# A two-block gated transformer on eight cores: the second attention started batch by batch, small inverse roots moved to GpSimd

## The chip, the cores and the metric

The kernel runs on the eight cores of one Trainium2 chip. Each core computes two of the sixteen batches, and no core talks to another. The metric is device time in microseconds of the slowest core. A core has TensorE (PE; its weight loads are PEld), VectorE (DVE), ScalarE (ACT), GpSimd (POOL) and SyncE (SP, which here only starts DMAs). Each runs its own instruction list in order; they meet at semaphores.

## The reference, cut to what matters

```python
x = x + tanh(g_xattn[0]) * cross_attention_0(layernorm(x), ctx)      # 16 heads of 8, rope, causal
x = x + tanh(g_ffn[0])   * moe_0(layernorm(x))                       # 4 experts, top 2, hidden 512, silu(up) * gate
# second attention: queries, keys and values from the rows of x, more keys and values from ctx
latents = layer_norm(layernorm(x), ln_l_w, ln_l_b)                   # 256 rows a batch
c       = layer_norm(ctx, ln_x_w, ln_x_b)                            # 64 rows a batch
q, (k, v) = latents @ Wq, concat(c, latents) @ Wkv                   # 8 heads of 64, 320 keys
q, k = l2norm(q) * q_scale, l2norm(k) * k_scale
out = softmax(8 * q @ k.T + mask) @ v
x = x + tanh(g_xattn[1]) * layer_norm(out @ Wo, ln_o_w, ln_o_b)
x = x + tanh(g_ffn[1])   * moe_1(layernorm(x))                       # 1 shared and 8 routed experts, top 4, hidden 341
```

All of it is float32. A product of two float32 matrices is made from three matmuls of parts: `hi` is the value rounded to the matmul's own format, `lo` is what is left over, and hi·hi + hi·lo + lo·hi are accumulated.

## The kernel before, in words

A core holds 2 batches of 256 rows, in four tiles of 128 rows (tiles 0 and 1 are batch 0). There are four stages, each written engine by engine.

**Pass A**, the first attention (`pass_a` on each engine). DVE takes row statistics and forms inverse roots in `rsqrt` (line 1063), a guess by integer arithmetic and two refinements: nine dependent instructions on DVE, each waiting for the one before (`link`). POOL meanwhile makes the causal mask `mneg` (lines 486 to 493), which PE loads into PSUM (line 557) ahead of the transposes of the normed rows (line 562). ACT rounds the expert weights as their DMAs land (`w0_hi_part`, line 847; two units ahead of the attention, three between the exponentials, the rest behind), and POOL forms their low halves (`lo_part`, line 454): twelve units, `W0_EARLY`, from the time that the queries are ready, three more once the rows of the next stage are made. The stage ends with four dummy matmuls on PE (`keep_clock_up`, line 539, two instructions each), the statistics and root of all four tiles on DVE, and the normed rows.

**Expert layer L0** (`ffn`), 16 hidden units of 128. PE turns the normed rows (line 681), forms the router's logits and runs, unit by unit, six up matmuls (line 664) and three down matmuls (line 673). ACT applies silu and rounds the product `h`, DVE multiplies, POOL forms `h_lo` (line 467). PE waits for the gates after the third unit and then turns them (line 692). Beside it ACT and POOL split the weights of the second attention and part of those of L1. At the end ACT copies the output to `acc`, PE turns it (line 713) and DVE adds it to `x` (line 1266).

**Pass C**, the second attention. `c_context` forms the keys and values of the context (6 matmuls); three dummy matmuls follow on PE. DVE takes statistics and roots of all four tiles, PE turns them, ACT makes `kv_hi` and `lat32`, DVE `kv_lo`. Then a list of work items is walked in the same order by every engine:

```python
START = [("p", "q", 0), ("p", "q", 1), ("p", "k", 0), ("p", "k", 1), ("tq", 0, 0), ("tq", 0, 2),
         ("p", "v", 0), ("p", "v", 1), ("p", "k", 2), ("p", "k", 3), ("tc", 0, 0), ("tk", 0, 0), ("tk", 0, 2)]
RAMP = [("p", "q", 2), ("p", "q", 3)]
```

`("p", "q", 0)` projects tile 0 to queries (three matmuls, line 728); ACT copies it, squares it (line 976), and DVE sums the squares of each head (line 1280). `tq`, `tk` and `tc` turn queries, keys and context keys, four transposes each (lines 752 and 743). `c_norms` runs `rsqrt` on the sums and scales the keys (line 1292). The items use banks 5 and 6 in turn.

Eight **slots** follow, one for each batch and pair of heads. Slot m turns the probabilities of m (12 transposes, line 780), forms the scores of m + 2 (two pairs, `t` = 0 and 1, line 765) and the values of m (12 matmuls, line 796). All scores use banks 0 and 1, so a pair waits until DVE has masked the pair before (line 1314). ACT takes the exponentials (line 1001), DVE the reciprocals of their sums, POOL scales (`p_normed`, line 475). `BESIDE_SLOT` places the rest of batch 1's work in slots 0 and 1 and batch 0's output projection in slot 4. Behind the slots come the other output projection (line 736), eight dummy matmuls on PE (two instructions each), and, on DVE, statistics, root, residual, statistics, root and normed rows for L1.

**Expert layer L1**, 24 units, is built like L0; its end goes out by two DMAs, one for each batch.

Of the kernel before, what the change touches and what calls it, by code (L numbers as in the profile page):

```python
# [24 lines left out]
P = 128  # L25
# [104 lines left out]
W0_EARLY, W0_NEXT, W1_IN_L0 = 12, 3, 5  # L130
# [80 lines left out]
def build(nc, ins, out):  # L211
    ctx = ExitStack()
    ds = bass.ds
    with ctx:
# [20 lines left out]
        warm = sb("warm", [P, 1])  # L235
# [18 lines left out]
        acc = sb("acc", [P, TOK], scope=scope_b)  # L254
# [4 lines left out]
        gT = sb("gT", [P, TOK], F32R, scope=scope_b)  # L259
        w0_raw, w0_lo, w0_hi = split_weights("w0", L0.cols, scope_b)  # L260
# [26 lines left out]
        key_row = sb("key_row", [P, NB, KEYS], scope=scope_c)  # L287
# [11 lines left out]
        ocT = sb("ocT", [P, NB, 4, NT], scope=scope_c)  # L299
        yn = sb("yn", [P, 2, P], scope=scope_c)  # L300
# [22 lines left out]
        def wide(ap, n):  # L323
# [13 lines left out]
        rw_ready, gate_ready, own = sem("rw_ready"), sem("gate_ready"), sem("dve_own")  # L337

# [8 lines left out]
        c_csq, c_cn, c_ct, c_c32, c_chi, c_clo, c_kvc, c_kc, c_vc = (sem(n) for n in (  # L347
            "c_ctx_squares", "c_ctx_rows", "c_ctx_turned", "c_ctx32", "c_ctx_hi", "c_ctx_lo", "c_ctx_products", "c_ctx_keys",
            "c_ctx_values"))
        c_setup, c_xn, c_t, c_lat32, c_hi, c_lo, c_proj, c_qk, c_sq, c_ss, c_v, c_rq, c_kcn, c_kn, c_turned, c_tq, c_tk = (  # L350
            sem(n) for n in (
                "c_setup", "c_rows", "c_rows_turned", "c_lat32", "c_kv_hi", "c_kv_lo", "c_projected", "c_qk_read",
                "c_squares", "c_sums", "c_values_read", "c_norms", "c_ctx_keys_normed", "c_keys_normed", "c_qk_turned", "c_qT", "c_kT"))
        c_s, c_sm, c_nb, c_exp, c_rd, c_pn, c_pt, c_p0, c_p1, c_p2, c_pv, c_o, c_y, c_yd, c_x = (sem(n) for n in (
            "c_scores", "c_masked", "c_bias", "c_exp", "c_sum_reciprocals", "c_p_normed", "c_p_turned", "c_pT0",
            "c_pT1", "c_pT2", "c_pv", "c_oT", "c_y", "c_y_read", "c_x"))

        class FfnSems:
            def __init__(self, L):
# [11 lines left out]
        G_BANKS = (5, X_BANK)  # L371

# [4 lines left out]
        START = [("p", "q", 0), ("p", "q", 1), ("p", "k", 0), ("p", "k", 1), ("tq", 0, 0), ("tq", 0, 2),  # L377
                 ("p", "v", 0), ("p", "v", 1), ("p", "k", 2), ("p", "k", 3), ("tc", 0, 0), ("tk", 0, 0), ("tk", 0, 2)]
        RAMP = [("p", "q", 2), ("p", "q", 3)]

        BESIDE_SLOT = {0: ([], [("tq", 1, 0), ("tq", 1, 2)]),
                       1: ([("p", "v", 2), ("p", "v", 3)], [("tk", 1, 0), ("tk", 1, 2)]),
                       4: ([], [("o", 0, 0)])}
        END = [("o", 1, 0)]
        WORK = START + RAMP + [w for both in BESIDE_SLOT.values() for part in both for w in part] + END
# [4 lines left out]
        PROJECTED = [w for w in WORK if w[0] == "p"]  # L390

# [8 lines left out]
        def bank_of(w):  # L400
            return bank[5 + WORK.index(w) % 2]

# [7 lines left out]
        PT_BANKS = (2, 3, 7)  # L410

        MIDDLE_BY_ACT = SLOTS - 2

        def beside(m):
            return BESIDE_SLOT.get(m, ([], []))

# [34 lines left out]
        def _(pool):  # L451
# [4 lines left out]

            def w1_lo_part(u):
                pool.wait_ge(w1_hi_made, u + 1)
                lo_part(w1_raw, w1_hi, w1_lo, L1.at(u), L1.unit_cols(u)).then_inc(w1_lo_made, 1)
# [25 lines left out]

            pool.wait_ge(first_loaded, 16)
            pool.tensor_copy(barred[:, :], pad).then_inc(pool_own, 1)
            pool.wait_ge(pool_own, 1)
            pool.tensor_tensor(barred[:, :], barred[:, :], C("barred"), ALU.add).then_inc(pool_own, 1)
            pool.wait_ge(pool_own, 2)  # L490
# [6 lines left out]
            pool.wait_ge(pool_own, 4)  # L497
# [5 lines left out]
            for u in range(W0_EARLY):  # L503
                if u == 6:
                    pool.dma_start(sel[:, :], ins["sel"]).then_inc(sel_loaded, 16)
                    pool.wait_ge(c_chi, 1)
                    pool.tensor_tensor(ctx_lo[:, :], ctx32[:, :], ctx_hi[:, :].bitcast(F32), ALU.subtract)\
                        .then_inc(c_clo, 1)
                w0_lo_part(u)
            pool.wait_ge(S_OF[L0.name].rows, 1)  # L510
# [7 lines left out]
            for u in range(L0.units):  # L518
# [3 lines left out]
            rest = list(range(W1_IN_L0, L1.units))  # L522

            pool.wait_ge(c_rq, 1)
            keys = kc32[:, :].rearrange("p (h c) -> p h c", h=H1)
            pool.tensor_tensor(keys, keys, rqb[:, 1, 0:H1].unsqueeze(2).to_broadcast([P, H1, C1]), ALU.mult)\
                .then_inc(c_kcn, 1)
            for m in range(SLOTS):
                for t in range(2):
                    p_normed(m, t)  # L530
                for u in rest[m * len(rest) // SLOTS:(m + 1) * len(rest) // SLOTS]:
                    w1_lo_part(u)
            for u in range(L1.units):
                h_low(L1, u)
# [3 lines left out]
        def _(pe):  # L538
# [86 lines left out]
            def c_context():  # L625

                pe.wait_ge(wa_lo_made, len(WA_PIECES))
                for to, w0 in ((bank[1], INNER), (bank[2], 2 * INNER)):
                    for q, (xt, wt) in enumerate(((ctx_hi, wa_hi), (ctx_hi, wa_lo), (ctx_lo, wa_hi))):
                        mm = pe.matmul(to[:, :], xt[:, :], wt[:, w0:w0 + INNER], start=(q == 0), stop=(q == 2))  # L630
                    mm.then_inc(c_kvc, 1)

            def ffn(L, w_hi, w_lo, split_done):
# [77 lines left out]
                pe.wait_ge(S.y_read, 1)  # L711
                for t in range(TILES):
                    mm = pe.transpose(bank[X_BANK][:, t * P:(t + 1) * P], acc[:, t * P:(t + 1) * P], eye[:, :])
                mm.then_inc(S.y_turned, 1)

            def c_work(w):

                n, to = WORK.index(w), bank_of(w)
                if n >= 2:
                    pe.wait_ge(*read_of(WORK[n - 2]))  # L720
                if w[0] == "p":
                    _, kind, t = w
# [21 lines left out]
                else:  # L744
                    if w[0] == "tq":
                        pe.wait_ge(c_qk, QK_TILES.index(("p", "q", 2 * b + 1)) + 1)
                    else:
                        pe.wait_ge(c_kn, b + 1)
# [7 lines left out]
            def c_scores(m, t):  # L756
# [4 lines left out]
                if m + t > 0:  # L761
                    pe.wait_ge(c_sm, 4 * m + 2 * t)
                for half in range(2):
                    part = slice(64 * half, 64 * half + 64)
                    pe.matmul(bank[half][:, 0:KEYS], qcT[part, b, g, t * P:(t + 1) * P], kcT[part, b, g, :],  # L765
                              start=True, stop=True).then_inc(c_s, 1)

            def c_turn_p(m, kt):
# [4 lines left out]
                if m > 0:  # L773
                    pe.wait_ge((c_p0, c_p1, c_p2)[kt], m)
                at = kt * P if kt < 2 or b == 0 else KEYS - P
# [24 lines left out]

            def pass_c():
                pe.wait_ge(c_xn, 1)
                for t in range(TILES):
                    mm = pe.transpose(bank[7][:, t * P:(t + 1) * P], xn[:, t, :], eye[:, :])
                mm.then_inc(c_t, 1)
                keep_clock_up(1)
                pe.wait_ge(c_hi, 1)
                for w in START:
# [3 lines left out]
                for t in range(2):  # L812
                    c_work(RAMP[t])
                    c_scores(1, t)
                for m in range(SLOTS):
                    first, second = beside(m)
                    for w in first:
                        c_work(w)
                    if m + AHEAD < SLOTS:
# [5 lines left out]
                    if m + AHEAD < SLOTS:  # L825
                        c_scores(m + AHEAD, 1)
                    c_values(m)
                for w in END:
# [7 lines left out]
            c_context()  # L836
            keep_clock_up(3)
# [6 lines left out]
        def _(act):  # L844
# [12 lines left out]
            def pass_a():  # L857
# [13 lines left out]
                hi_early = W0_UNITS  # L871
# [29 lines left out]

            def c_context_in():
                act.wait_ge(c_kvc, 1)
                act.copy(kc32[:, :], bank[1][:, :])
                act.activation(sq[:, 1, :], bank[1][:, :], ACT.Square).then_inc(c_csq, 1)
                act.wait_ge(c_kvc, 2)
                act.copy(vc32[:, :], bank[2][:, :]).then_inc(c_vc, 1)

            def ffn(L):
# [41 lines left out]
                if L is L0:  # L951

                    act.activation(warm[:, :], tg[:, 0:1], ACT.Exp)
                act.wait_ge(S.down, L.units)
                act.copy(acc[:, :], bank[Y_BANK][:, :]).then_inc(S.y_read, 1)

            def c_inputs():
                act.wait_ge(c_t, 1)
                for to, done in ((kv_hi, c_hi), (lat32, c_lat32)):
                    act.activation(to[:, :], bank[7][:, :], ACT.Identity, scale=col("ln_l_w"),  # L960
                                   bias=col("ln_l_b")).then_inc(done, 1)

            def c_work(w):

                from_ = bank_of(w)
                if w[0] == "p":
# [5 lines left out]
                    n = QK_TILES.index(w)  # L972
                    act.copy((q32 if kind == "q" else k32)[:, t, :], from_[:, :]).then_inc(c_qk, 1)
                    if n >= 1:
                        act.wait_ge(c_ss, n)
                    act.activation(sq[:, n % 2, :], from_[:, :], ACT.Square).then_inc(c_sq, 1)  # L976
# [47 lines left out]
            def pass_c():  # L1024
                c_context_in()
                c_inputs()
                act.wait_ge(c_setup, 1)
                for w in START:
                    c_work(w)
                c_exps(0, 0)  # L1030
                c_exps(0, 1)
                for t in range(2):
                    c_work(RAMP[t])
                    c_exps(1, t)
                for m in range(SLOTS):
                    first, second = beside(m)
# [3 lines left out]
                    if m + AHEAD < SLOTS:  # L1040
# [3 lines left out]
                    if m + AHEAD < SLOTS:  # L1044
                        c_exps(m + AHEAD, 1)
                    c_o_in(m)

# [7 lines left out]
        def _(dve):  # L1055
# [8 lines left out]
            def rsqrt(v, n, mul=1.0, add=LN_EPS, least=None, buf=rs, at=0):  # L1064

                a, y, s = (buf[:, k, at:at + n] for k in range(3))
                if least is None:
# [368 lines left out]
```

## Time and profile before

| | us |
|---|---|
| three runs: median (lowest to highest) | 229.19 (227.98 to 230.11) |
| the profiled execution, its own time | 227.81 |
| its span on the slowest core, core 5 (the eight cores: 222.9 to 226.0) | 226.0 |
| busy on core 5: PE, DVE, ACT, POOL | 191.4, 143.3, 129.4, 120.6 |

Busy time says little by itself: PE is busy 85% of the span, but the dummy matmuls count as busy, and a matmul at half clock counts double. The chain that ended last is 54% PE, 18% DVE, 11% ACT, 6% POOL: between the two expert layers, where PE leads, it changes engine every microsecond or so. Stages on core 5: pass A to 31, L0 to 76, pass C to 161, L1 to the end.

### The profile page before, as it was taken

Reading aid. Unit: us, or ns where it says so; the run is one execution under the profiler, and the core shown is the slowest. Engines: PE = TensorE matmul, PEld = TensorE weight load, DVE = VectorE, ACT = ScalarE, POOL = GpSimd, SP = SyncE. Lnnn points to the kernel's source line nnn. Section 1 sums busy time; section 2 is a strip of 40 time slices with the busy share of each in tenths; the row PEclk is TensorE's granted clock in tenths of the full one; section 3 lists DMA queues with packets and bytes.
Section 4 is the critical chain, followed back from the end, with each engine's and each line's share of the span. In section 5 each row is a group of like instructions: output and inputs, shape, how many; then the busy total and the mean of one; then the engine's idle time right before and its main releaser. Section 6 shows DMA issues by size and latency. Waiting matters only on the chain.

```text
span 226.0 us, 3054 instructions; the slowest of 8 cores (222.9 to 226.0 us)
## 1 busy us (share of the span) xinstructions
PE 191.4 (85%) x929; PEld 134.1 (59%) x929; DVE 143.3 (63%) x410; ACT 129.4 (57%) x277; POOL 120.6 (53%) x129
## 2 busy tenths in 40 slices
PE   0789959999998676877988999679979999999982
PEld 0548538868885433534654575445457788888851
DVE  1766744585666284947696756787577656657541
ACT  3139244898884537869669876640146554554531
POOL 0249950878679500207949998920004856565560
PEclk9999975899999999998899999999999999999996
DMA  5899999300000000000000000000000000000001
GB/s 115 221 250 327 332 320 338 112 0 0 3 0 1 0 1 0 3 0 1 0 0 3 0 0 4 0 0 0 3 0 0 0 1 4 0 0 0 0 0 46
DMA packets 4993, 11.80 MB, mean 52 GB/s; under 512 B 497, under 2 KB 2290, under 8 KB 4850
## 3 DMA queue, kind: packets, MB, share of 16 engines
q1 hardware_dynamic: 4258, 10.07, 14.5%
q0 software_dynamic: 144, 1.18, 1.6%
q10 hardware_dynamic: 576, 0.38, 0.8%
q8 instruction: 7, 0.11, 0.2%
q14 instruction: 8, 0.07, 0.1%
HBM read 11.36 MB, written 0.26 MB: 51 GB/s over the span
## 4 chain that ended last, share of the span: by engine, by line
PE 54%; DVE 18%; ACT 11%; POOL 6%; issue 6%; DMA 2%; POOLq 1%; ACTq 0%; DVEq 0%
PE bank L664 22%; PE bank L673 9%; DVE sc L1314 4%; POOL h_lo L467 3%; ACT sc L1001 3%; PE bank L796 2%; PE bank L780 2%; PE bank L765 2%; DMA first<-in_first 2%; PE bank L728 2%; PE bank L736 2%; PE bank L706 2%; DVE small L1318 1%; POOL sc L475 1%; ACT sq L976 1%
## 5 line engine op out<-in xcount | busy, mean ns | idle before, releaser
L467 POOL TENSOR_TENSOR h_lo<-h,h_hi 128x512 fp32r<-128x512 f32 (+1 forms) x40 | 51.3, 1293 | 48.0 <-ACT h_hi L926 47.9
L454 POOL TENSOR_TENSOR w_lo<-w_raw,w_hi 128x384 fp32r<-128x384 f32 (+1 forms) x40 | 39.1, 999 | 11.5 <-DVE g L1224 6.7
L1238 DVE TENSOR_TENSOR h<-act_t,bank 128x512 f32<-128x512 f32 (+1 forms) x38 | 26.1, 687 | 25.4 <-ACT act_t L917 25.3
L917 ACT ACTIVATE act_t<-bank 128x512 f32<-128x512 f32 (+1 forms) x40 | 23.8, 598 | 27.5 <-PE bank L664 27.4
L664 PE MATMUL bank<-xs_hi,w_hi 128*128 128x512 f32 (+1 forms) x80 | 33.2, 415 | 1.5 <-ACT act_t L917 1.2
L664 PE MATMUL bank<-xs_hi,w_lo 128*128 128x512 f32 (+1 forms) x80 | 32.6, 408 | 0.0
L664 PE MATMUL bank<-xs_lo,w_hi 128*128 128x512 f32 (+1 forms) x80 | 32.3, 408 | 0.0
L475 POOL TENSOR_TENSOR sc<-sc,small 128x320 f32<-128x320 f32 x32 | 22.3, 720 | 12.9 <-DVE small L1325 12.3
L1249 DVE TENSOR_TENSOR h<-h,bank 128x512 f32<-128x512 f32 (+1 forms) x38 | 25.8, 686 | 3.3
L926 ACT CAST h_hi<-h 128x512 fp32r<-128x512 f32 (+1 forms) x40 | 24.3, 614 | 4.1 <-DVE h L1238 2.2
L1001 ACT ACTIVATE sc<-sc,small,rqb 128x320 f32<-128x320 f32 x32 | 20.6, 647 | 8.1 <-DVE small L1318 8.0
L673 PE MATMUL bank<-h_lo,w_hi 128*128 128x512 f32 (+1 forms) x40 | 16.5, 412 | 3.9 <-POOL h_lo L467 3.9
L664 PEld LDWEIGHTS bank<-xs_hi,w_hi 128*128 128x128 f32 (+1 forms) x80 | 15.8, 197 | 6.5 <-ACT act_t L917 1.6
L1314 DVE CUSTOM_DVE_ANT_0 sc<-bank,key_row 128x320 f32<-128x320 f32 x32 | 14.3, 485 | 6.8 <-PE bank L765 6.8
L847 ACT CAST w_hi<-w_raw 128x384 fp32r<-128x384 f32 (+1 forms) x40 | 18.2, 511 | 0.0
L664 PEld LDWEIGHTS bank<-xs_hi,w_lo 128*128 128x128 f32 (+1 forms) x80 | 15.8, 197 | 3.4
L664 PEld LDWEIGHTS bank<-xs_lo,w_hi 128*128 128x128 f32 (+1 forms) x80 | 15.5, 197 | 3.5
L673 PE MATMUL bank<-h_hi,w_hi 128*128 128x512 f32 (+1 forms) x40 | 15.8, 395 | 0.0
L673 PE MATMUL bank<-h_hi,w_lo 128*128 128x512 f32 (+1 forms) x40 | 15.7, 393 | 0.0
L765 PE MATMUL bank<-kcT,qcT 64*128 64x320 f32 x64 | 12.9, 477 | 3.0 <-DVE small L1314 2.9
L780 PE MATMUL bank<-eye,sc 128*128 128x128 f32 (+1 forms) x96 | 13.5, 296 | 0.3 <-POOL sc L475 0.3
L780 PEld LDWEIGHTS bank<-eye,sc 128*128 128x128 f32 (+1 forms) x96 | 11.2, 146 | 3.9 <-issue 3.0
(216 smaller groups left out, 323.4 us busy)
## 6 DMA issues: line engine op xcount, KB each, us to landing
w_raw<-in_w SPq DMA_DIRECT2D x7, 576.0 KB, 18.4
w_raw<-in_w SPq DMA_DIRECT2D x8, 384.0 KB, 8.4
sel<-in_sel POOLq DMA_DIRECT2D x1, 1152.0 KB, 12.0
wa_raw<-in_wa SPq DMA_DIRECT2D x2, 384.0 KB, 9.9
w_raw<-in_w SPq DMA_DIRECT2D x1, 573.0 KB, 23.1
x_res<-in_x SPq DMA_DIRECT2D x2, 128.0 KB, 5.9
wA<-in_wA SPq DMA_DIRECT2D x1, 256.0 KB, 4.7
wo<-in_wo SPq DMA_DIRECT2D x1, 256.0 KB, 9.4
```

The costliest lines, as they stand in the source:

```text
L454: return pool.tensor_tensor(lo[:, at:at + width], raw[:, at:at + width], hi[:, at:at + width].bitcast(F32), ALU.subtract)
L467: pool.tensor_tensor(h_lo[0:w, u % HS_BUFS, :], h32[0:w, u % H_BUFS, :], h_hi[0:w, u % HS_BUFS, :].bitcast(F32), ALU.subtract).then_inc(S. ...
L475: ins_ = pool.tensor_tensor(p, p, smalls[m % 3][:, 3, it:it + 1].to_broadcast([P, KEYS]), ALU.mult)
L664: mm = pe.matmul(to[0:w, :], wt[:, at:at + w], xt[:, :], start=(q == 0), stop=(q == 2))
L673: mm = pe.matmul(bank[Y_BANK][:, :], wt[0:w, at:at + P], ht[0:w, u % HS_BUFS, :], start=(u == 0 and q == 0), stop=(u == L.units - 1 and q ...
L780: mm = pe.transpose(bank[PT_BANKS[kt]][0:r, to:to + P], sc[:, m % 3, it, at:at + r], eye[:, :])
L917: act.activation(act_t[0:w, u % 2, :], bank[A_BANKS[u % 2]][0:w, :], ACT.Silu).then_inc(S.silu, 1)
L926: act.copy(h_hi[0:w, u % HS_BUFS, :], h32[0:w, u % H_BUFS, :]).then_inc(S.hi, 1)
L1001: ins_ = act.activation(s_, s_, ACT.Exp, scale=rqb[:, 1, at:at + 1], bias=small[:, 1, it:it + 1], accum_out=small[:, 2, it:it + 1])
L1238: ins_ = dve.tensor_tensor(h, a, b, ALU.mult)
L1249: dve.tensor_tensor(h, h, bank[G_BANKS[p % 2]][0:w, :], ALU.mult).then_inc(S.gated, 1)
L1314: dve.tensor_tensor_reduce(sc[:, m % 3, it, :], bank[half][:, 0:KEYS], key_row[:, b, :], 1.0, NEG, ALU.add, ALU.max, small[:, 0, it:it + 1 ...
```

## The change: what it does

- **Roots.** Six `rsqrt` calls of 2 to 4 columns go to POOL (`inverse_root`: one instruction that scales and adds, one that raises to the power -0.5), and so does the root of the context keys' sums, 8 columns, which leaves `c_norms(0)`. DVE gives the variances (`r_given`) and waits for the result (`r_made`). The first stands ahead of the mask on POOL. Three calls stay on DVE: the norms of q and k (32 columns), `c_add(0)`, and the rows of batch 0 before L1.
- **Weights.** ACT rounds four units of L0's weights early, not two; POOL makes 11 low halves early and 4 after the rows. Five more low halves of L1's weights move from the slots to the start of pass C (`W1_IN_START`), three before and two after the norms.
- **Between L0 and pass C.** The two context products stand ahead of L0's last two down units; `acc`, its transposes, the residual, statistics, roots and normed rows go batch by batch; DVE's set-up and the context's sum move ahead of the residual; three dummy matmuls become four, and one in the ramp shrinks to half.
- **Order of pass C.** Batch 0 begins alone: keys first, squares before copies, keys scaled out of PSUM by halves. Batch 1's rows are turned and rounded beside it, and its projections go to slots 0, 1 and 3. The first three pairs of scores get banks of their own. In slots 2 and 3 the scores come after the values.

```diff
-W0_EARLY, W0_NEXT, W1_IN_L0 = 12, 3, 5
+W0_EARLY, W0_NEXT, W1_IN_L0, W1_IN_START = 11, 4, 5, 5
...
+        START = [("p", "k", 0), ("p", "k", 1), ("p", "q", 0), ("p", "q", 1), ("tq", 0, 0), ("tc", 0, 0), ("tq", 0, 2),
+                 ("p", "v", 0), ("tk", 0, 0), ("tk", 0, 2)]
+        START_BANK = dict(zip(START, (5, 2, 6, 4, 6, 1, 4, 6, 0, 5)))
+        RAMP = [("p", "v", 1)]
+        BESIDE_SLOT = {0: ([], [("p", "k", 2), ("p", "k", 3)], []),
+                       1: ([], [("p", "q", 2), ("p", "q", 3)], [("tq", 1, 0), ("tq", 1, 2)]),
+                       2: ([], [], [("tk", 1, 0)]),
+                       3: ([], [("tk", 1, 2), ("p", "v", 2), ("p", "v", 3)], []),
+                       4: ([], [("o", 0, 0)], [])}
+        LATE_SCORES = (2, 3)
...
+        SCORE_BANKS = {(m, t): {(0, 1): (2, 7), (1, 0): (4, 3)}.get((m, t), (0, 1)) for m in range(SLOTS) for t in range(2)}
...
+            def inverse_root(to, v, n, own_count, mul=1.0, add=LN_EPS, least=None):
+                if least is None:
+                    ins_ = pool.tensor_scalar(to, v, mul, add, ALU.mult, ALU.add)
...
+                ins_.then_inc(pool_own, 1)
+                pool.wait_ge(pool_own, own_count)
+                return pool.tensor_tensor(to, to, minus_half[:, 0:1].to_broadcast([P, n]), ALU.pow)
...
+            pool.wait_ge(r_given, 1)
+            inverse_root(rs[:, 1, 1:4], mv[:, 1:4, 1], 3, 2).then_inc(r_made, 1)
             pool.wait_ge(first_loaded, 16)
             pool.tensor_copy(barred[:, :], pad).then_inc(pool_own, 1)
...
+            pool.wait_ge(c_lo, 1)
+            for u in range(W1_IN_L0, W1_IN_L0 + W1_IN_START):
+                if u == W1_IN_L0 + 3:
+                    pool.wait_ge(c_rq, 1)
+                w1_lo_part(u)
...
                     if L.down_slot(v) >= L.units:
+                        if L is L0 and v >= L.units - 2:
+                            c_context(v - L.units + 2)
                         down(v)
...
+                    if m in LATE_SCORES:
+                        c_scores(m + AHEAD, 0)
+                        c_scores(m + AHEAD, 1)
...
-            c_context()
-            keep_clock_up(3)
+            keep_clock_up(4, to=1)
             pass_c()
             keep_clock_up(8)
...
-                hi_early = W0_UNITS
+                hi_early = 2 * W0_UNITS
...
-                r = rsqrt(mv[:, :, 1], TILES)
+                row_stats((1, 3), given=True)
+                r = root_made(TILES, 0, 2)
```

## Rows read from the trace of the kernel before

**Rows 1.** Timeline, 0 to 13 us: start, length (us), engine, line, operation, count, [idle, releaser].
```profile
6.43 0.31 DVE L1119 BATCH_NORM_AGGREGATE mv<-stat 128x2 f32<-128x6 f32 x3
...
6.47 0.24 POOL L487 CAST barred<-first 128x64 f32<-128x64 uint8 x1 [6.02 <-DMA first<-in_first]
...
8.16 1.19 PE L557 MATMUL bank<-mneg,eye_r 128*128 128x256 f32 x4 [0.93 <-POOL eye_r L493]
```

**Rows 2.** Timeline, the end of pass A.
```profile
22.41 5.76 POOL L454 TENSOR_TENSOR w_lo<-w_raw,w_hi 128x384 fp32r<-128x384 f32 x6
...
24.86 3.60 PE L542 MATMUL bank<-wA,eye 128*128 128x512 f32 x8
...
26.38 1.82 DVE L1068 TENSOR_SCALAR rs<-mv 128x4 f32<-128x4 f32 x1
...
31.15 1.09 PE L681 MATMUL bank<-eye,xn 128*128 128x128 f32 x4 [2.69 <-ACT xn L898]
```

**Rows 3.** Groups by line: operation, shapes, count | busy us, mean ns | idle before.
```profile
L499 POOL TENSOR_TENSOR rw_r<-later,rw_r 128x4 fp32r<-128x4 f32 x1 | 0.2, 203 | 0.1
...
L1080 DVE TENSOR_TENSOR rs<-rs 128x2 f32<-128x2 f32 x4 | 0.6, 161 | 0.1
...
L526 POOL TENSOR_TENSOR kc<-kc,rqb 128x512 f32<-128x512 f32 x1 | 1.5, 1496 | 16.7 <-DVEq L1299 16.7
```

**Rows 4.** PE by windows: stretch, length, busy (instructions), granted clock, DMA share, GB/s.
```profile
28.50:31.10 2.60, 0.00 (x0) 0.90 0.98 304
31.10:33.00 1.90, 1.85 (x7) 0.50 0.96 320
```

**Rows 5.** Timeline, gates turned in L0: on core 5, then rows and gates on core 4.
```profile
41.72 0.60 PE L692 MATMUL bank<-eye,g 128*128 128x128 f32 x4
...
31.23 0.63 PE L681 MATMUL bank<-eye,xn 128*128 128x128 f32 x4 [2.95 <-ACT xn L898]
39.07 0.60 PE L692 MATMUL bank<-eye,g 128*128 128x128 f32 x4
```

**Rows 6.** Timeline, from the end of L0 to the first keys and queries.
```profile
75.71 0.49 PE L673 MATMUL bank<-h_lo,w_hi 128*128 128x512 f32 x1 [1.22 <-POOL h_lo L467]
...
77.58 0.76 DVE L1266 TENSOR_TENSOR x_res<-bank,x_res 128x256 f32<-128x256 f32 x2 [4.78 <-PE bank L713]
...
78.78 2.74 PE L542 MATMUL bank<-wo,eye 128*128 128x512 f32 x6
82.65 0.66 PE L804 MATMUL bank<-eye,xn 128*128 128x128 f32 x4 [1.13 <-DVE xn L1100]
...
85.57 0.50 PE L728 MATMUL bank<-wa_hi,kv_lo 128*128 128x512 f32 x1 [0.67 <-DVE kv_lo L1371]
```

**Rows 7.** Timeline, the norms, the first masked scores, the first turned probabilities.
```profile
91.12 0.18 DVE L1070 TENSOR_SCALAR rqb<-ss 128x40 f32<-128x40 f32 x1
...
92.96 0.20 DVE L1081 SCALAR_TENSOR_TENSOR rqb<-rqb 128x40 f32<-128x40 f32 x1
...
97.98 0.49 DVE L1314 CUSTOM_DVE_ANT_0 sc<-bank,key_row 128x320 f32<-128x320 f32 x1 [1.45 <-PE bank L765]
...
105.78 2.82 PE L780 MATMUL bank<-eye,sc 128*128 128x128 f32 x12 [0.33 <-POOL sc L475]
```

**Rows 8.** All engines by windows, slots 0 to 4: PE, PEld, DVE, ACT, POOL, clock.
```profile
105.78:138.11 32.33, 29.91 (x198) 19.18 (x198) 22.37 (x78) 24.03 (x63) 28.04 (x36) 0.95 0.00 1
```

**Rows 9.** Groups by line, from 85 to 152 us.
```profile
L1280 DVE TENSOR_REDUCE ss<-sq 128x8 f32<-128x512 f32 x8 | 5.3, 681 | 2.8 <-ACT sq L976 2.8
```

**Rows 10.** PE by windows, the projections alone (line 728).
```profile
85.00:116.00 31.00, 10.16 (x34) 0.94 0.00 1
```

**Rows 11.** Timeline, the end of pass C.
```profile
154.05 7.03 PE L542 MATMUL bank<-wo,eye 128*128 128x512 f32 x16
...
161.25 0.66 PE L681 MATMUL bank<-eye,xn 128*128 128x128 f32 x4 [0.17 <-DVE xn L1100]
```

**Rows 12.** Timeline, the end of L1.
```profile
222.78 0.76 DVE L1266 TENSOR_TENSOR x_res<-bank,x_res 128x256 f32<-128x256 f32 x2 [4.46 <-PE bank L713]
```

More of the change, by code:

```diff
@@ L390, in build @@
         PROJECTED = [w for w in WORK if w[0] == "p"]
+        KEPT = [w for w in QK_TILES if w not in START[:2]]
         def read_of(w):
@@ L400, in bank_of @@
         def bank_of(w):
-            return bank[5 + WORK.index(w) % 2]
+            return bank[START_BANK[w] if w in START else 5 + REST.index(w) % 2]
         def sum_at(kind, t):
@@ L811, in pass_c @@
                 c_scores(0, 1)
-                for t in range(2):
-                    c_work(RAMP[t])
-                    c_scores(1, t)
+                for w in RAMP:
+                    c_work(w)
+                c_scores(1, 0)
+                c_scores(1, 1)
                 for m in range(SLOTS):
-                    first, second = beside(m)
+                    first, second, third = beside(m)
                     for w in first:
                         c_work(w)
-                    if m + AHEAD < SLOTS:
+                    if m + AHEAD < SLOTS and m not in LATE_SCORES:
                         c_scores(m + AHEAD, 0)
@@ L1043, in pass_c @@
                         c_work(w)
-                    if m + AHEAD < SLOTS:
+                    if m + AHEAD < SLOTS and m not in LATE_SCORES:
                         c_exps(m + AHEAD, 1)
                     c_o_in(m)
+                    for w in third:
+                        c_work(w)
+                    if m in LATE_SCORES:
+                        c_exps(m + AHEAD, 0)
+                        c_exps(m + AHEAD, 1)
             pass_a()
@@ L1387, in pass_c @@
                 for m in range(SLOTS):
-                    first, second = beside(m)
-                    for w in first:
-                        c_work(w)
+                    first, second, third = beside(m)
+                    if m in LATE_SCORES:
+                        c_p_in(m)
                     if m + AHEAD < SLOTS:
                         c_masked(m + AHEAD, 0)
-                    if m < MIDDLE_BY_ACT:
+                    if m < MIDDLE_BY_ACT and m not in LATE_SCORES:
                         c_p_in(m)
-                    for w in second:
-                        c_work(w)
                     if m + AHEAD < SLOTS:
@@ L1399, in pass_c @@
                         c_reciprocals(m + AHEAD, 0)
-                    if m == 0:
+                    for w in first + second + third:
+                        c_work(w)
+                    if m == 1:
                         c_norms(1)
@@ L1415, in _ @@
             ffn(L1)
+            for b in range(NB):
+                residual(L1, b)
 PER_CORE = ("x", "ctx_1024", "mask_BxS2_bf0", "mask_BxS2_bk0")
```

330 lines of the change are left out of this document (214 added, 116 removed).

## The prediction

> **What bounds the kernel now.** I read the chain that ended last, then the timeline around each change of stage, then the granted clock by windows, on the slowest core and on a core beside it. Inside the two expert layers PE leads and the change leaves them alone. What it touches are three stretches in which one engine waits for the next.
>
> *Pass A.* DVE has the variances at 6.74; POOL starts the mask at 6.47, and PE cannot start the mask's matmuls before 8.16 [rows 1]. At the end of the stage the first instruction of DVE's root takes 1.82 us, until POOL's run of low halves ends at 28.17, though such an instruction takes 0.16 elsewhere; the dummy matmuls end at 28.46, and PE then waits 2.69 us for normed rows [rows 2, 3]. In that gap the granted clock falls from 1.0 to 0.50, which is 1.2 GHz instead of 2.4, and it is there all through the next window [rows 4]. On core 5 the gates are turned 10.57 us after the rows (31.15 to 41.72); on core 4, after a gap of 2.95 us but without a fall, 7.84 us (31.23 to 39.07) [rows 2, 5].
>
> *The way into pass C.* PE's last product of L0 starts at 75.71, the rows are turned at 82.65, the first low part of the latents is used at 85.57, the first scores are masked at 97.98, and the first probabilities are turned at 105.78 [rows 6, 7]. These 30 us are a latency chain over four engines. Slots 0 to 4 then take 32.33 us, of which PE is busy 29.91 [rows 8].
>
> *The way out.* the 16 dummy instructions run from 154.05 to 161.08, and PE turns the rows of L1 at 161.25, having waited 0.17 us for DVE [rows 11]. The chain of roots on DVE and PE's dummies end together.
>
> **Part by part.** *The price of a root on POOL.* No row shows a power. POOL's two-input instruction on 4 columns takes 0.203 us, its dearest one on 512 columns here 1.50 [rows 3]. I take 0.20, by the row of the same shape, and keep 1.50 for the range; below 0.20 it can hardly go. A root is then two instructions with hand-overs, about 0.65 us against nine on DVE. The Trainium skill (GPSIMD Engine Reference, section 8, Key points) speaks against this move: for elementwise work VectorE is about twice as fast. The rows show 0.203 against 0.161; by the rule the four instructions of the two roots in pass A would cost about 0.5 us more in all, and the forecast would be 225.9.
>
> *The first root* stands ahead of the mask on POOL. It starts at 6.78 and leaves POOL at 7.3, so the mask comes 0.8 us later, and PE, which takes the mask first, turns the queries 0.8 us later although they are ready earlier. **This is a loss of 0.8 us**, and the rest of the attention moves with it. ACT's two early casts fall into its wait for the context's mean.
>
> *The root before L0.* With the casts earlier, POOL forms its 11 early halves without the holes that it had: by count (its start moved by 0.8, 11 halves of 0.96, a DMA start, a copy's low half) it ends at about 26. The variances come at 27.2, the root at 27.75, ACT's rows at 28.9. PE's dummies now end at 28.46 + 0.8 = 29.3. So the rows are turned at about 29.35 instead of 31.15: **-1.8 us**, and next in line are PE's own dummies.
>
> *The clock in L0.* No gap is left in front of the rows, so I expect L0 to start at full clock, as on core 4: 10.57 - 7.84 = **-2.7 us** on the slowest core. Bounds: 0, if something else makes the clock fall, and 2.7.
>
> *L0 to pass C.* The six context matmuls fill PE's waits for the last `h_lo` (the last of them 1.22 us [rows 6]) and delay nothing. DVE's set-up and context sum go into 4.78 us of DVE's idle time [rows 6]; where they overlap POOL's last halves they may be held as the root in rows 2 was, by up to 0.5 us. The residual of batch 0 is ready at 77.2 to 77.7, its root at 79.4, its rows at about 80.4. But PE's four dummies (eight instructions; six take 2.74 [rows 6]) run until 80.8, so the rows are turned there: 1.9 us earlier. Half as wide, `kv_hi` and `kv_lo` follow faster: first low part used at 82.5, **3.1 us earlier**.
>
> *The ramp.* The norms of batch 0 wait for four sums of 0.68 each [rows 9] behind four squares; I get 86.7, and with nine instructions (2.05 from 91.12 to 93.16 [rows 7]) 88.75, against 93.16. Keys scaled by halves, turned, scored: first masked scores at 91.95, **6.0 us earlier**. The three pairs with banks of their own save two waits; then scores (2, 0) wait for the masking of (1, 1), which stands on DVE behind the reciprocals, so PE is idle from about 95.0 to 98.0. First probabilities turned at 98.7, **7.1 us earlier**.
>
> *The slots take most of that back.* Moved into them are four projections (34 matmuls take 10.16 us, so 0.90 each [rows 10]: 3.6 us of PE), with their copies, squares and sums; the norms of batch 1 go from slot 0 to slot 1. Walking the lists in order, I get slots 0 to 4 of 6.25, 6.7, 9.55, 9.5 and 6.4 us, together 38.4 against 32.33 [rows 8]. Slots 2 and 3 are long for two reasons. In slot 1 DVE has the sums, the norms and the scaled keys to do, and the copy that the values of slot 2 need comes only behind them: PE idle from 113.15 to 116.1. And in slots 2 and 3 both pairs of late scores use banks 0 and 1, so PE stands while DVE masks the first pair, twice 0.6 to 0.75 us, and again 0.6 for the next slot's pair; a value projection waits 0.85 for its bank. Net at the start of slot 5: 7.1 - 6.1 = **-1.0 us**.
>
> *The clock in pass C.* The walk has two PE gaps of about 3.0 us, as long as those of rows 2 and 5, after which core 5's clock fell and core 4's did not. Each can cost from 0 to the 2.7 us seen there; in the slots ACT and DVE cover part. I take 1.2 for each, a little under half, on the slowest core: **+2.4 us**, bounds 0 and 5.4.
>
> *The five low halves moved on POOL* stand where POOL had nothing to do, and the root of the context keys is off the chain; both nothing. If the cover went, five halves of 0.96 would stand before the first scaled probabilities.
>
> *The way out.* Two roots of nine instructions (0.161 each [rows 3], 1.8 us with hand-overs) become 0.65 each and save 2.3 us of DVE's chain, but the 16 dummies are unchanged and start at the same point behind the last projection. Rows can be turned 0.17 us earlier [rows 11]: **-0.15 us**; the rest is hidden. *The end of L1:* `acc` by halves lets the second batch's residual end about 0.5 us sooner than 223.54 [rows 12]: **-0.5 us**.
>
> **Sum.** -1.8 - 2.7 - 1.0 + 2.4 - 0.15 - 0.5 = -3.75 us, against the profiled execution's own 227.81: 224.1. That execution stands 1.38 below the median of the runs; on the median's footing, 225.4.
>
> **Rivals.** *The ramp's gain is kept* (chance 0.19). If DVE and ACT interleave better than my walk, the slots grow only by the 3.6 us of moved PE work: 7.1 - 3.6 = 3.5 instead of 1.0; with no fall of the clock in pass C: 225.4 - 2.5 - 2.4 = 220.5. For it: PE was busy 29.91 of 32.33 us, so it is not far from full. Against it: DVE's order in slot 1.
>
> *The clock falls elsewhere instead* (0.24). If it falls in both new gaps as long as on core 5 in L0, 225.4 + 3.0 = 228.4; if it still falls at L0's start, which the slowest of eight cores would show, 225.4 + 2.7 = 228.1. For it: gaps of this length are in the new order by its own waits. Against it: core 4 kept its clock, and 2.7 is the longest fall of the two cores. No change that can be told.
>
> *The power is dear* (0.12), the one on the other side. If POOL's power costs p more than 0.20, the first root delays the mask by p and the second adds p: 2p - 0.25 at L0's start. Into pass C the roots of the context and of batch 0 stand in a row on POOL, 2p - 0.4 beyond PE's dummies; on the way out 2p - 2.15 beyond them. It decides from p = 1.1, where the gain of 3.8 is gone; from p = 1.5 the kernel is slower by over 1%; at p = 2.0, a power of 2.2 us, 225.4 + 3.75 + 3.6 + 1.85 = 234.6. For it: nothing in the trace bounds a power function on POOL. Against it: every POOL instruction on few columns takes 0.2 us.
>
> That the change does not do what it says is no case of its own: every wait that I walked is in the diff.
>
> **Numbers.** Forecast 0.45, gain kept 0.19, clock elsewhere 0.24, dear power 0.12. About 1% (2.3 us) is what can be told from no change: faster is below 226.9. Faster takes the forecast but for 0.02, and the kept gain: 0.62. Same takes the clock and that 0.02: 0.26. Slower is the dear power, 0.12. The range goes from 221.5, most of the kept gain, to 229.5, which takes in both clock cases and a power of about 1.5 us.
>
> **What would show it.** Right: PE's rows of L0 turned near 29.4 with no idle time before them and a clock of 1.0; the mask's matmuls about 0.8 us later than before; the first probabilities turned about 23 us after L0's last product instead of 30; slots 2 and 3 over 9 us; dummies up to the rows of L1. Wrong: POOL's power over 0.5 us; a clock of 0.50 behind 29 us on all cores; slots 0 to 4 near 34 us, or near 42.

## The result, and the profile after

The changed kernel takes **232.73 us** (median of four runs, 232.46 to 233.24) against 229.37 for the kernel before on the same chip: a ratio of **1.016, 95% interval 1.010 to 1.021**. It is slower by some 3.4 us; 225.4 was forecast. In the profiled execution core 2 is the slowest, with a span of 230.6 us. Times below are medians that leave out runs in a slower state, in which a die's cores show a lower granted clock: for the kernel with the late scores set apart that is 220.9 us, and 221.4 with its one such run of 240.0.

The early part and the way into pass C went about as forecast. Timeline of PE and DVE on core 2 of the changed kernel (start, length, engine, line, operation, count, [idle, releaser]):

```profile
30.31 0.63 PE L725 MATMUL bank<-eye,xn 128*128 128x128 f32 x4 [0.68 <-ACT xn L981]
...
72.11 0.49 PE L717 MATMUL bank<-h_lo,w_hi 128*128 128x512 f32 x1 [0.54 <-POOL h_lo L489]
...
78.03 0.66 PE L872 MATMUL bank<-eye,xn 128*128 128x128 f32 x4 [0.82 <-DVE xn L1215]
...
80.16 0.63 PE L883 MATMUL bank<-wa_hi,kv_lo 128*128 128x512 f32 x2
...
89.11 0.49 DVE L1457 CUSTOM_DVE_ANT_0 sc<-bank,key_row 128x320 f32<-128x320 f32 x1 [1.73 <-PE bank L826]
...
94.90 0.81 PE L826 MATMUL bank<-kcT,qcT 64*128 64x320 f32 x4 [2.96 <-DVE small L1457]
95.64 2.72 PE L843 MATMUL bank<-eye,sc 128*128 128x128 f32 x12
```

From the last product of L0 to the first turned probabilities it is now 95.64 - 72.11 = 23.5 us, where [rows 6, 7] have 30.1. With L0 at full clock that makes the slots start at 95.64 instead of 105.78. Nearly everything is lost behind that, in slots 2 to 4:

```profile
103.19 1.53 PE L843 MATMUL bank<-eye,sc 128*128 128x128 f32 x12
...
109.32 1.47 PE L843 MATMUL bank<-eye,sc 128*128 128x128 f32 x12
114.11 1.97 PE L859 MATMUL bank<-pcT,v 128*64 128x256 f32 x8 [3.33 <-DVE pcT L1475]
...
119.00 1.44 PE L826 MATMUL bank<-kcT,qcT 64*128 64x320 f32 x4 [0.82 <-issue]
121.61 1.44 PE L826 MATMUL bank<-kcT,qcT 64*128 64x320 f32 x4 [1.17 <-DVE small L1457]
122.98 2.82 PE L843 MATMUL bank<-eye,sc 128*128 128x128 f32 x12
...
131.94 0.81 PE L826 MATMUL bank<-kcT,qcT 64*128 64x320 f32 x4 [1.20 <-DVE small L1457]
133.91 1.44 PE L826 MATMUL bank<-kcT,qcT 64*128 64x320 f32 x4 [1.17 <-DVE small L1457]
135.28 2.82 PE L843 MATMUL bank<-eye,sc 128*128 128x128 f32 x12
...
143.93 1.53 PE L843 MATMUL bank<-eye,sc 128*128 128x128 f32 x12
```

Each `eye,sc` row with twelve instructions begins a slot, so, from 95.64 on, slots 0 to 4 take 7.55, 6.13, 13.66, 12.30 and 8.65 us (forecast: 6.25, 6.7, 9.55, 9.5 and 6.4). The same twelve transposes last 1.53 us in slot 1 and 2.82 in slots 3 and 4. The windows say why (length, busy us of PE, PEld, DVE, ACT and POOL with instructions, granted clock, DMA share, GB/s):

```profile
30.30:38.10 7.80, 6.48 (x32) 4.92 (x33) 4.69 (x20) 5.45 (x9) 4.15 (x5) 1.00 0.96 317
95.64:143.93 48.29, 40.53 (x212) 26.15 (x210) 21.95 (x80) 28.04 (x71) 24.71 (x32) 0.75 0.00 1
95.80:99.20 3.40, 3.40 (x15) 3.07 (x15) 2.10 (x7) 2.21 (x7) 3.40 (x6) 0.50 0.00 0
112.50:126.00 13.50, 9.89 (x38) 5.78 (x39) 4.01 (x15) 4.14 (x11) 4.83 (x7) 0.51 0.00 1
133.00:140.00 7.00, 6.09 (x26) 5.25 (x27) 3.32 (x13) 4.21 (x12) 4.70 (x6) 0.52 0.00 0
```

L0 starts at a clock of 1.0 on all eight cores; [rows 4] had 0.50. In pass C of core 2 the clock is at its lower level, 1.2 GHz, three times: for 3.4 us in slot 0, behind the wait of 2.96 us, for 13.6 us from 112.9 on, and again for 7 from 133.3 on, where [rows 8] have 0.95 over all five slots. All eight cores show the first fall. Seven show the long one, beginning between 112 and 115 us and ending between 124 and 128; core 5, the fastest, has 0.50 there only from about 119 to 123. Slots 0 to 4 take 42.3 us on core 5 and 45.4 to 48.3 on the others.

### The profile page after: what moved, and what is told of

It reads as the page before. It is cut to its first block, busy times and chain, and to the rows that moved or that the text cites. A ratio compares the mean times of both kernels' runs of the same rounds, so it can differ in the third digit from the quotient of the medians.

```text
span 230.6 us, 3053 instructions; the slowest of 8 cores (225.8 to 230.6 us)
## 1 busy us (share of the span) xinstructions
PE 192.2 (83%) x933; PEld 136.1 (59%) x933; DVE 132.6 (57%) x368; ACT 128.9 (56%) x280; POOL 129.2 (56%) x144
## 4 chain that ended last, share of the span: by engine, by line
PE 60%; DVE 14%; ACT 9%; POOL 8%; issue 5%; DMA 2%; POOLq 1%; ACTq 0%; DVEq 0%
PE bank L708 20%; PE bank L717 9%; PE bank L826 5%; PE bank L843 4%; PE bank L859 4%; DVE sc L1457 3%; POOL h_lo L489 3%; PE bank L586 3%; PE bank L783 2%; ACT sc L1092 2%; DMA ctxr<-in_ctx 2%; PE bank L792 2%; PE bank L750 2%; POOL w_lo L466 1%; DVE ss L1413 1%
## 5 line engine op out<-in xcount | busy, mean ns | idle before, releaser
L489 POOL TENSOR_TENSOR h_lo<-h,h_hi 128x512 fp32r<-128x512 f32 (+1 forms) x40 | 51.4, 1293 | 36.4 <-ACT h_hi L1002 36.3
L497 POOL TENSOR_TENSOR sc<-sc,small 128x320 f32<-128x320 f32 x32 | 23.3, 750 | 28.3 <-DVE small L1468 27.6
L708 PE MATMUL bank<-xs_hi,w_hi 128*128 128x512 f32 (+1 forms) x80 | 32.0, 401 | 2.8 <-ACT act_t L993 2.2
L708 PE MATMUL bank<-xs_hi,w_lo 128*128 128x512 f32 (+1 forms) x80 | 31.5, 393 | 0.0
L708 PE MATMUL bank<-xs_lo,w_hi 128*128 128x512 f32 (+1 forms) x80 | 31.3, 395 | 0.0
L826 PE MATMUL bank<-kcT,qcT 64*128 64x320 f32 x64 | 14.3, 534 | 7.6 <-DVE small L1457 6.5
L708 PEld LDWEIGHTS bank<-xs_hi,w_hi 128*128 128x128 f32 (+1 forms) x80 | 15.0, 188 | 7.8 <-ACT act_t L993 3.1
L708 PEld LDWEIGHTS bank<-xs_hi,w_lo 128*128 128x128 f32 (+1 forms) x80 | 15.0, 188 | 3.3
L708 PEld LDWEIGHTS bank<-xs_lo,w_hi 128*128 128x128 f32 (+1 forms) x80 | 14.9, 188 | 3.3
L843 PE MATMUL bank<-eye,sc 128*128 128x128 f32 (+1 forms) x96 | 16.0, 330 | 0.0
L843 PEld LDWEIGHTS bank<-eye,sc 128*128 128x128 f32 (+1 forms) x96 | 13.3, 164 | 4.0 <-issue 3.4
```

The costliest lines, as they stand in the source:

```text
L489: pool.tensor_tensor(h_lo[0:w, u % HS_BUFS, :], h32[0:w, u % H_BUFS, :], h_hi[0:w, u % HS_BUFS, :].bitcast(F32), ALU.subtract).then_inc(S. ...
L497: ins_ = pool.tensor_tensor(p, p, smalls[m % 3][:, 3, it:it + 1].to_broadcast([P, KEYS]), ALU.mult)
L708: mm = pe.matmul(to[0:w, :], wt[:, at:at + w], xt[:, :], start=(q == 0), stop=(q == 2))
L826: pe.matmul(bank[SCORE_BANKS[m, t][half]][:, 0:KEYS], qcT[part, b, g, t * P:(t + 1) * P], kcT[part, b, g, :], start=True, stop=True).then_ ...
L843: mm = pe.transpose(bank[PT_BANKS[kt]][0:r, to:to + P], sc[:, m % 3, it, at:at + r], eye[:, :])
```

## The experiments

Two theories stood at the start. **A:** the loss is TensorE's clock, which falls in the waits that the new order opens. **B:** the loss is these waits themselves, and slow matmuls only fill them. Ratios are against the kernel before on the same chip; the changed kernel stands at 1.016.

**Fill the waits with dummies.** Late pairs are the scores (4, 0) to (5, 1), which slots 2 and 3 now form behind their values, and with them the first pair of slot 4, (6, 0): each goes through banks 0 and 1 shortly behind the one before.

```
+ before scores (2, 0): 3 dummies into the next item's bank; before values (2): 3
+ before the scores (4, 1), (5, 1) and (6, 0): 1 each; before (4, 0): a half
```

> The changed kernel with dummy matmuls of 0.43 to 2.6 us placed on PE where it waits in slots 0 to 4 of pass C (three before the scores of slot 2, three before the values of slot 2, one or a half before each late pair of scores); nothing else. Theory A, the loss is TensorE's clock: the windows from 95 to 140 us show a granted clock near 1.0, slots 0 to 4 shrink from 47 to 48 us to about 41 on every core, the time falls from 232.7 to about 225.5. Theory B, the loss is the waits themselves (the norms on DVE in slot 1, the late scores through two banks): the slow matmuls were only filling waits, slots 0 to 4 stay over 45 us, the time is 231 or more.

Measured: 228.5 us, ratio 1.001 [0.996, 1.006]. Windows of core 0:

```profile
94.10:135.32 41.22, 37.70 (x227) 21.89 (x225) 22.40 (x80) 27.71 (x71) 24.74 (x32) 1.00 0.00 1
112.50:126.00 13.50, 11.36 (x64) 5.79 (x60) 3.77 (x16) 6.79 (x16) 4.75 (x7) 1.00 0.00 0
```

More work on PE made the five slots shorter: 41.2 us on seven cores, none of which falls there, against 45.4 to 48.3 (42.3 on core 5). For the slots A holds; the time lies between the two forecasts. The median fell by less than the slots, and the profiled execution shows why: core 1 still fell from 124 to 131 and ended at 226.3, three more cores fell behind the slots, between 144 and 155, and ended at 223.6 to 225.4, and the four without a fall in pass C ended at 222.0 to 223.0. Even with the waits filled the kernel is only level with the one before.

**The middle copy of slot 2 ahead of the scaled keys.**

```
  m == 1:  c_norms(1); c_reciprocals(3, 1)
+          c_p_in(2)
           scaled_keys(1)
```

> The changed kernel with DVE's copy of the middle turned probabilities of slot 2 moved ahead of the scaled keys of batch 1 (1.80 us); nothing else. Theory A (clock): PE's wait before the values of slot 2 falls from 3.3 to about 1.6 us, the clock falls later or not at all behind it, slot 2 loses 1.8 us and up to 4 more: 227 to 230.5. Theory B (waits): the keys are late by the 0.7 of the copy and the late scores follow them, so at most 1.8 us come back and likely about 1: 231 to 232.

Measured: 231.0 us, 1.011 [1.003, 1.018], which the intervals don't tell from the changed kernel's 1.016. PE on core 0, then two of its windows:

```profile
107.82 1.47 PE L843 MATMUL bank<-eye,sc 128*128 128x128 f32 x12
110.90 1.08 PE L859 MATMUL bank<-pcT,v 128*64 128x256 f32 x8 [1.61 <-DVE pcT L1475]
...
116.24 0.81 PE L826 MATMUL bank<-kcT,qcT 64*128 64x320 f32 x4 [1.17 <-DVE small L1457]
116.98 1.53 PE L843 MATMUL bank<-eye,sc 128*128 128x128 f32 x12
```

```profile
112.50:126.00 13.50, 8.43 (x54) 4.99 (x54) 4.23 (x19) 6.94 (x17) 5.75 (x7) 1.00 0.01 1
128.00:132.00 4.00, 4.00 (x22) 3.56 (x21) 2.23 (x7) 2.68 (x7) 3.86 (x6) 0.60 0.00 0
```

The wait before the values falls from 3.33 to 1.61 us and slot 2 from 13.66 to 9.16, on the five cores on which the clock now stays up to 128 at least. On three it falls at 113 to 117, and cores 0 and 4 fall from 146 to 157 instead, so the time of the slowest core gains little. The size of the effect in the slot is A's, the time is B's.

**Dummies in that one wait alone.**

```
+ m == 2: 3 dummies before c_values(2), nothing else
```

> The changed kernel with three dummies (2.6 us) in one place alone, before the values of slot 2, where PE waits 3.3 us for DVE. If that wait is what makes the clock fall from 112.5 on, the 13 us of 0.50 behind it go on most cores, slots 2 and 3 lose about 5 of their 26 us there, the fall at 94 to 97 stays, and the time is 227 to 229. If the run of 1.2 us waits for the late scores suffices by itself, the clock falls a few us later instead, behind 115 to 120, and the time is 230 to 232.

Measured: 230.4 us, 1.011 [1.004, 1.019]. PE on core 0:

```profile
110.14 2.84 PE L586 MATMUL bank<-wo,eye 128*128 128x512 f32 x6
113.63 1.08 PE L859 MATMUL bank<-pcT,v 128*64 128x256 f32 x8 [0.66 <-issue]
...
118.68 0.81 PE L826 MATMUL bank<-kcT,qcT 64*128 64x320 f32 x4 [1.17 <-DVE small L1465]
119.42 2.67 PE L843 MATMUL bank<-eye,sc 128*128 128x128 f32 x12
```

The fall at 112.5 is gone on all eight cores, so the 3.3 us wait did start it. But six cores fall at 118 to 120, behind the waits for the late scores, and all eight at 129 to 132: the second reading of the expectation. Without the 3.3 us wait the late ones still bring the clock down, for 3.4 us each time (6.8 once, on core 1) instead of 10 to 14.

**Late scores set apart** (late_apart), with the dummies of slots 0 and 2 kept:

```
  slot 2: turns, (dummies), values, tk(1, 0), scores (4, 0)
  slot 3: turns, scores (4, 1), v2, v3, scores (5, 0), tk(1, 2), values, scores (5, 1)
  slot 4: turns, scores (6, 0), o(0), scores (6, 1), values      # ACT and DVE follow
```

> fill_gaps with the late scores set apart: the pairs (4, 0), (4, 1), (5, 0), (5, 1), (6, 0) still share two banks, but PE turns probabilities, projects or forms values between one pair and the next; the dummies between them are gone, those before the scores of slot 2 and the values of slot 2 stay. If the rest of the miss (41.2 us for slots 0 to 4 at full clock against the 38.4 forecast) is PE standing 1.2 us for each pair's masking, and 1.6 for a bank behind ACT, slots 0 to 4 take 38 to 39 us where the clock stays at 1.0, and the time is about 226. If those waits only hide the softmax chain of slots 4 and 5 on ACT, DVE and POOL, PE waits for the scaled probabilities instead, slots 0 to 4 stay above 40.5 and the time at 228.

Measured: **220.9 us, 0.971** [0.962, 0.980]. Core 0, PE in slot 3 and the window of slots 0 to 4:

```profile
116.91 1.53 PE L843 MATMUL bank<-eye,sc 128*128 128x128 f32 x12
118.37 0.81 PE L826 MATMUL bank<-kcT,qcT 64*128 64x320 f32 x4
...
120.70 0.81 PE L826 MATMUL bank<-kcT,qcT 64*128 64x320 f32 x4
121.44 0.66 PE L808 MATMUL bank<-eye,k 128*128 128x128 f32 x4
122.02 1.08 PE L859 MATMUL bank<-pcT,v 128*64 128x256 f32 x8
...
124.36 1.53 PE L843 MATMUL bank<-eye,sc 128*128 128x128 f32 x12
```

```profile
95.50:131.82 36.32, 34.66 (x220) 21.07 (x218) 22.42 (x80) 27.26 (x71) 24.82 (x32) 1.00 0.00 1
```

At most 0.4 us of waiting is left before a pair of scores, slot 3 is 7.45 us instead of 11.5 in the kernel with all waits filled, and the five slots 36.3 instead of 41.2. So the late waits, with the one of 1.6 us for a bank behind ACT, cost 4.9 us at full clock, where the forecast's 38.4 had room for 2.1, and all eight cores keep the clock through pass C. The dummies did not make the 11.5: with the copy first and none of them, slot 3 takes 11.50 on the four cores on which the clock holds through it.

**The same order without dummies (order_only).**

> The changed kernel with the late scores set apart as in late_apart and no dummies added. If the late scores' waits were worth the 5 us that late_apart's slots 0 to 4 lost against fill_gaps (36.3 against 41.2 at full clock), they go here too; what stays over late_apart's 221.4 is the clock behind the two gaps of 3 us: 1.3 us for the one at 94, as no_fill showed, and 0 to 3 for the one at 111: 222.7 to 225.7. If without the dummies the clock falls as long as in the changed kernel, slots 2 to 4 stay over 27 us and the time is over 228.

Measured: 227.7 us, 0.999 [0.995, 1.003], above the expected range. PE on core 0 and a window:

```profile
112.95 1.98 PE L859 MATMUL bank<-pcT,v 128*64 128x256 f32 x8 [3.33 <-DVE pcT L1499]
...
119.22 2.83 PE L843 MATMUL bank<-eye,sc 128*128 128x128 f32 x12
```

```profile
112.50:122.00 9.50, 8.22 (x34) 4.70 (x34) 2.12 (x7) 2.52 (x7) 2.24 (x3) 0.50 0.00 0
```

With the 3.33 us wait back, the fall at 112 to 115 is back on every core, 7 to 10 us long, although no late pair waits more than 0.8 us behind it now, and the five slots take 39.5 to 41.5 us against the 36.3 with dummies. What I had not expected is a second fall on all eight cores, beginning at 148 to 151, which stretches the dummies of the way out (o(1) to the rows of L1 takes 10.4 us on core 0, 8.7 in late_apart). The order of slots 5 to 7 is the same in both kernels; why only one falls there is not settled.

**The early part alone, on the kernel before (early_only); then with the first root left on DVE (early_root1_dve).**

```
  before:  W0_EARLY, W0_NEXT = 11, 4; hi_early = 2 * W0_UNITS; roots 1 and 2 by inverse_root on POOL
- second kernel:  r = root_made(3, 1, 1)
+                 r = rsqrt(mv[:, 1:4, 1], 3, at=1, buf=rs)
```

> The kernel before with the early part of the change alone: 11 and 4 early low halves instead of 12 and 3, four early casts on ACT, the first two roots on POOL by a power; pass C and the way out as before. If the early part is the gain that the changed kernel's trace shows (rows of L0 turned near 30, no fall of the clock behind them, gates turned near 38 on every core instead of 38.9 to 41.7), the time is about 226.5, some 2.8 us under the kernel before. If the gain is eaten before the end (a fall of the clock that moves to a later stage, the 1.6 us by which the mask is late), within 1 us of the kernel before.

> As early_only, but the first root is left on DVE with its nine instructions, so that POOL starts with the mask again. If the power's 0.85 us delays the mask matmuls and these lead pass A, they start near 8.2 instead of 9.8 us, the rows of L0 are turned about 1.2 us earlier than in early_only, and the time is about 225.3. If DVE's queue is what leads, the rows stay near 30 and the time is that of early_only.

Measured: 225.1 us, **0.986** [0.979, 0.992], and 224.6 us, **0.983** [0.977, 0.990]. The early part is worth about 3 us (1.8 to 4.8 by the interval), as expected; rows of L0 to gates takes 7.82 to 7.86 us on every core of both. Leaving the first root on DVE is better by 0.5 in the median, within the intervals. In its trace the mask's matmuls start 2.2 to 2.7 us behind the first product on five cores but 3.9 to 4.2 on three. On those three the first product itself comes about a microsecond earlier: by the span's start the mask's matmuls begin at 7.8 to 8.7 us on all eight cores, against 8.6 to 9.5 in early_only and 7.6 to 8.5 in the kernel before. So most of the delay of the mask is avoided.

**All in one** (all_in_one): late_apart, copy first, first root on DVE, 12 dummies instead of 16 on the way out, one and a half calls of dummies before the values of slot 2 instead of three. **No fill:** the same without any dummies in the slots.

```
- keep_clock_up(8)            # ahead of L1, both kernels
+ keep_clock_up(6)
- fill(...)                   # slots 0 and 2, no fill only
```

> late_apart with the first root back on DVE, the middle copy of slot 2 ahead of the scaled keys (and one and a half dummies there instead of three), and 12 dummy instructions instead of 16 on the way out. By the pieces: late_apart's time less 0.5 to 1.2 (mask earlier), less 1.3 to 1.8 (copy), less 1.7 (four dummies; the rows of L1 were ready 1.7 us before the dummies ended): 222 to 223. If the rows of L1 come later than the shorter run of dummies, the last term is smaller; if the clock falls in pass C all the same, 225 or more.

> all_in_one without any of the dummies in slots 0 and 2. If the order alone, with its shorter gaps, keeps the clock, the time is that of all_in_one within 1 us. If a gap of about 3 us before the scores of slot 2 and one of 1.7 before the values of slot 2 still let it fall, the granted clock shows 0.50 behind 95 us for about 3 us on most cores, perhaps again behind 112, and the time is 1.5 to 4 us over all_in_one.

Measured: **218.7 us, 0.961** [0.955, 0.966], and 219.9 us, 0.966 [0.958, 0.975]. The first beats both kernels, and the expected range as well. Without dummies, core 0:

```profile
94.09 0.81 PE L824 MATMUL bank<-kcT,qcT 64*128 64x320 f32 x4 [2.96 <-DVE small L1479]
94.83 2.82 PE L841 MATMUL bank<-eye,sc 128*128 128x128 f32 x12
...
111.58 1.08 PE L857 MATMUL bank<-pcT,v 128*64 128x256 f32 x8 [1.61 <-DVE pcT L1497]
```

```profile
94.00:97.00 3.00, 2.91 (x14) 2.41 (x15) 1.59 (x8) 1.97 (x5) 3.00 (x5) 0.64 0.00 0
112.50:126.00 13.50, 12.43 (x82) 7.52 (x81) 6.06 (x26) 9.27 (x25) 7.81 (x10) 1.00 0.00 0
```

The 2.96 us wait still brings a fall of 3.4 us on every core, the 1.61 us wait none. This separates the two means: once the long wait of slot 2 is halved and the late scores are apart, dummies save 1.2 us in the median, between the two readings of the expectation; the intervals don't tell it from nothing.

## Why the prediction was wrong

Span of the slowest core, core 5 before and core 2 after, step by step; the two rows of slots part 48.29 at the 41.22 that the kernel with filled waits took at full clock. Core 5's 32.33 holds a short fall of its own (105.7 to 109.1), worth 0.4: on cores without one the same slots took 31.9.

| step | forecast | measured |
|---|---|---|
| rows of L0 turned | -1.8 | -0.8 (31.15 to 30.31) |
| rows to gates in L0 | -2.7 | -2.8 (10.57 to 7.82) |
| gates to the first turned probabilities | -7.1 | -6.6 (64.06 to 57.51) |
| slots 0 to 4 at full clock | +6.1 | **+8.9** (32.33 to 41.22) |
| clock in pass C | +2.4 | **+7.1** (41.22 to 48.29) |
| slot 5 to o(1) | 0 | 0 (14.08 both) |
| o(1) to the rows of L1 | -0.15 | -0.3 (9.06 to 8.73) |
| L1 to the end | -0.5 | -0.9 (64.75 to 63.86) |
| sum | -3.75 | +4.6 |

**The step that failed is the clock in pass C.** Its mechanism was named and both waits were found at their places and nearly at their lengths: 2.96 us before the scores of slot 2, 3.33 before the values of slot 2, against two of about 3.0. The term was mis-sized. I priced two falls, each by the one of L0 [rows 5], 2.7 us at most, and took 1.2 for each; the bound of 5.4 was too low as well. Core 2 shows three falls. Against the same slots with filled waits (5.9, 6.9, 10.6, 11.5 and 6.3) they cost 0.9 us in slots 0 and 1, 3.9 in slots 2 and 3, and 2.3 in slot 4. The second is dearer than any fall of L0: the clock came back only during slot 3's projections, at 126 to 127. The third, from 133 on at two late pairs, was not in the sum at all. The late pairs go with a longer second fall too: it lasts 10 to 14 us on seven cores here, and 7 to 10 behind the same 3.33 us wait in order_only, where they are set apart. In slot 2 alone the fall cost 3.1 us (13.67 on core 0 of the changed kernel; 10.59, from 108.83 to 119.42, with dummies in that wait and nothing else changed). I had also let ACT and DVE cover part of it. They covered little: at full clock PE's 9.89 busy us from 112.5 to 126 would be some 4.5 fewer, an estimate by the transposes' 2.82 and 1.53, and slots 2 and 3 lost 3.9.

The Trainium skill (TensorE: Matmul & The Clock Gate, Part 1) says that the array's default is the throttled state and that activity releases it. The trace agrees: adding dummy matmuls shortened the five slots from 45.4 to 48.3 us to 41.2 on seven cores.

**The second miss is the walk through slots 2 and 3**, by 3.0 us. Slots 0, 1 and 4 at full clock are 5.9, 6.9 and 6.3 against 6.25, 6.7 and 6.4. Slots 2 and 3 are 10.6 and 11.5 against 9.55 and 9.5. The waits for the masking of a late pair are 1.17 to 1.20 us each, not 0.6 to 0.75, and the value projection waits 1.63 for a bank behind ACT's exponentials, not 0.85. I had named all of them. Together that is 1.17 + 1.20 + 1.17 + 1.63 = 5.2 us, where I had 2.7 to 3.0; setting the pairs apart took 4.9 off, so they stood almost fully on the path.

**The rivals.** The one that came is *the clock falls elsewhere instead*, given 0.24, but at 232.7 and not at 228.4, and so on the slower side, which I had reserved for the power. *The ramp's gain is kept* is refuted: the gain was there, 6.6 us, and was spent twice over. *The power is dear* is not the cause, although the price was wrong:

```profile
7.31 0.85 POOL L477 TENSOR_TENSOR rs<-rs,minus_half 128x3 f32<-128x3 f32 x1
...
27.89 1.05 POOL L477 TENSOR_TENSOR rs<-rs,minus_half 128x4 f32<-128x4 f32 x1
...
73.44 1.66 POOL L477 TENSOR_TENSOR rqb<-rqb,minus_half 128x8 f32<-128x8 f32 x1
...
77.70 0.69 POOL L477 TENSOR_TENSOR rs<-rs,minus_half 128x2 f32<-128x2 f32 x1
```

These are rows of POOL's timeline on core 2 of the changed kernel. A power on POOL takes 0.69 to 1.05 us on 2 to 4 columns, 0.5 to 0.85 over the 0.20 that I took from [rows 3], below the excess of 1.1 from which the rival decides; over 0.5 us, it is one of the signs of being wrong that I had named. On the 8 columns of the context keys' root it takes 1.66, an excess of 1.46, but the whole way into pass C came only 0.6 us later than forecast, and the rows of L0 1.0. By the rule of the Trainium skill (GPSIMD Engine Reference, section 8, Key points), a factor of two, it would be about 0.32, an estimate from the 0.161 that DVE's instruction takes in [rows 3]; the measurement decides.

**What was right.** The first root delays the mask, and by more than the 0.8 forecast: the mask's matmuls start 3.66 us behind the first product (9.80 and 6.14), 2.13 before (8.16 and 6.03), so 1.5. That is most of why the rows of L0 gained 0.8 and not 1.8; PE waits 0.68 there for ACT's rows, where I had its own dummies as the last to end. The clock behind them stays up on every core, as forecast, and early_only shows the gain alone. The ramp is right to 0.6 us, power included: it shows as the 0.82 us that PE waits for DVE's rows at 78.03. The way out stays hidden by dummies:

```profile
159.87 7.03 PE L586 MATMUL bank<-wo,eye 128*128 128x512 f32 x16
...
166.74 0.60 PE L725 MATMUL bank<-eye,xn 128*128 128x128 f32 x4
```

PE turns the rows without idle time, while DVE had them at 165.05; with 12 dummies and all_in_one's order, o(1) to the rows of L1 takes 7.1 us on seven cores instead of 8.7.

## What to carry to other kernels

Price a wait that a new order opens on TensorE twice: its length, and what the matmuls behind it lose until the clock is back, over the whole stretch in which further waits follow. A kernel with dummies in the waits tells the two apart in one run, and moving one copy or one pair of matmuls can then be worth more than the stage that was being shortened. On eight cores the slowest one sets the time, so a fall that some cores avoid buys little until all do.

## What the runs showed of the hardware

The power on POOL grows with the columns: 0.70, 0.85, 1.05 and 1.66 us for 2, 3, 4 and 8, about 0.16 us a column and 0.38 for the rest, worked out from the first and the last. Cores that ran the same order did not fall alike: in the kernel with the copy first, five kept the clock through slot 2 and three did not, with the same wait of 1.6 us before its values. Falls at 144 to 156, in the unchanged slots 5 to 7, came and went between the profiled executions (none before the change, all eight cores in order_only, one in all_in_one); their cause is open.
